# When the last sums of a mixture-of-experts layer take up their shared parts, and when their rows are asked for

## What was changed

On TensorE, the shared parts of group g + 2 are issued after the first parts of group g, for g from 2 to 5, and wait for the product of group g - 2. Before, those of group g + 3 were issued after the first parts of group g, for g from 1 to 4, and waited for the product of group g - 1. On SyncE, the loads of groups 2 and up are issued after all four loads of group 0 have landed.

```diff
@@ block.sync
             for t in range(GT):
                 load_y(0, t, 1, y_first[t])
             for g in range(1, GROUPS):
+                if g == 2:
+
+                    for t in range(GT):
+                        sp.wait_ge(y_first[t], 16)
                 if g >= Y_SLOTS:
                     sp.wait_ge(first_done, g - Y_SLOTS + 1)
                     sp.wait_ge(sum_set, g - Y_SLOTS + 1)
@@ block.tensor
             for g in range(GROUPS):
                 for t in range(GT):
                     first_part(g, t)
-                if g >= 1 and g + 3 < GROUPS:
-                    pe.wait_ge(gated_set, g)
-                    shared_parts(g + 3)
+                if g >= 2 and g + 2 < GROUPS:
+                    pe.wait_ge(gated_set, g - 1)
+                    shared_parts(g + 2)
```

## What the kernel has to compute

```python
x = L0_attn_x                                   # (4, 1024, 256) float32
xn = _layernorm(x)
s = time_mix(xn, ...)                           # the recurrent block, with its own residual

# the feed-forward block on xn, 8 experts of width 128, two for each token
comb = (one_hot(topk_idx, E) * topk_w[..., None]).sum(1)
g = einsum('th,ehi->tei', xn, w_gate)
u = einsum('th,ehi->tei', xn, w_up)
y = einsum('tei,eih->teh', _silu(g) * u, w_down)
routed = einsum('teh,te->th', y, comb)
shared = _silu(xn @ sw_gate) * (xn @ sw_up) @ sw_down

out = x + s * _silu(routed + shared)
```

## Where the time went without the edit

| | us |
|---|---|
| median of 3 runs | 367.68 |
| lowest, highest | 366.14, 368.51 |
| the profiled execution's own time | 367.86 |
| its span | 366.1 |
| VectorE busy | 275.0 |
| TensorE busy (matmuls) | 311.1 |
| last VectorE instruction ends | 357.7 |

### Profiler output for the unedited kernel

One profiled execution on the slowest core, in us unless ns is written; L12 is line 12 of the kernel. 1 busy time (PEld: TensorE's weight loads), 2 busy tenths in 40 slices (PEclk: granted clock), 3 DMA queues, 4 the chain that ended last, 5 costly groups with the idle time before them and its releaser, 6 DMA issues.

```text
span 366.1 us, 6403 instructions
## 1 busy us (share of the span) xinstructions
PE 311.1 (85%) x1663; PEld 233.0 (64%) x1663; DVE 275.0 (75%) x725; ACT 207.0 (57%) x503; POOL 183.1 (50%) x194
## 2 busy tenths in 40 slices
PE   5597989867998999999989999999999998666620
PEld 5375656324555556556558999999999986455510
DVE  4877878999889999999964878878787870343490
ACT  3687887837647746736217777777777650121130
POOL 3214172007787787777023666666666662222270
PEclk9589999995999999999999999999999999687995
DMA  7979995002222222222401667776777723994233
GB/s 244 384 306 315 304 284 155 1 0 101 90 79 80 87 89 87 101 101 94 139 0 47 212 184 238 218 244 184 225 231 221 216 91 119 373 387 176 95 111 118
DMA packets 44097, 61.60 MB, mean 168 GB/s; under 512 B 4637, under 2 KB 35232, under 8 KB 43808
## 3 DMA queue, kind: packets, MB, share of 16 engines
q1 hardware_dynamic: 37152, 44.32, 39.6%
q0 software_dynamic: 6480, 16.85, 12.4%
q10 hardware_dynamic: 432, 0.02, 0.1%
HBM read 30.76 MB, written 31.33 MB: 170 GB/s over the span
## 4 chain that ended last, share of the span: by engine, by line
PE 66%; DVE 15%; ACT 6%; issue 5%; DMA 4%; POOL 2%; SPq 0%; ACTq 0%; DVEq 0%; POOLq 0%
PE bank L1214 18%; PE bank L1121 9%; PE bank L1123 9%; PE bank L1122 8%; PE bank L1332 5%; PE bank L1385 3%; ACT rows L494 3%; PE bank L1380 3%; DVE bank L1073 3%; PE bank L1133 2%; PE bank L1351 2%; DMA wx_lo<-expert_rows 2%; PE bank L1228 2%; DVE rows L1082 2%; PE bank L1179 1%
## 5 line engine op out<-in xcount | busy, mean ns | idle before, releaser
L451 POOL DMA_INDIRECT sorted_rows<-rows,place x64 | 68.2, 1065 | 43.5 <-issue 43.5
L463 POOL DMA_INDIRECT expert_rows<-scratch,dest x71 | 70.0, 986 | 37.9 <-issue 19.9
L1214 PE MATMUL bank<-scratch,wa 128*128 128x512 f32 x96 | 46.2, 627 | 2.7 <-DVE scratch L947 1.8
L1121 PE MATMUL bank<-wx_hi,in_hi 128*128 x142 | 46.2, 325 | 0.3 <-DVE in_lo L1043 0.3
L1123 PE MATMUL bank<-wx_hi,in_lo 128*128 x142 | 40.0, 282 | 0.0
L1122 PE MATMUL bank<-wx_lo,in_hi 128*128 x142 | 39.8, 280 | 0.0
L1043 DVE TENSOR_TENSOR in_lo<-bank,in_hi 128x256 fp32r<-128x256 f32 x71 | 29.9, 421 | 13.0 <-ACT in_hi L680 12.4
L706 ACT ACTIVATE bank<-bank 128x1024 f32<-128x1024 f32 (+1 forms) x9 | 8.2, 913 | 45.3 <-DVE bank L1073 45.3
L1214 PEld LDWEIGHTS bank<-scratch,wa 128*128 128x128 f32 x96 | 18.5, 202 | 23.2 <-issue 21.0
L685 ACT ACTIVATE scratch<-bank 128x128 f32<-128x128 f32 x71 | 19.8, 278 | 23.6 <-PE bank L1123 23.6
L1214 PE MATMUL bank<-xring,wa 128*128 128x512 f32 x64 | 29.7, 597 | 3.1 <-ACT scratch L606 2.3
(11 more groups left out here) (197 smaller groups left out, 861.7 us busy)
## 6 DMA issues: line engine op xcount, KB each, us to landing
sorted_rows<-pad_row SPq DMA_DIRECT2D x1, 9159.0 KB, 33.8
xring<-sorted_rows SPq DMA_DIRECT2D x71, 129.0 KB, 2.6
rows<-x SPq DMA_DIRECT2D x8, 512.0 KB, 8.1
wx_lo<-expert_rows SPq DMA_DIRECT2D x4, 1024.0 KB, 11.3
scratch<-expert_w SPq DMA_DIRECT2D x2, 1536.0 KB, 11.7
wx_hi<-expert_rows SPq DMA_DIRECT2D x3, 1024.0 KB, 14.1
scratch<-x SPq DMA_DIRECT2D x5, 512.0 KB
out<-scratch SPq DMA_DIRECT2D x5, 512.0 KB, 2.9
```

The costliest lines, as they stand in the source:

```text
L451: nc.gpsimd.indirect_dma_start(sorted_rows, bass.IndirectOffsetOnAxis(ap=place[:, t:t + 1], axis=0), rows[:, t, :], None).then_inc(scatter ...
L463: nc.gpsimd.indirect_dma_start(expert_rows, bass.IndirectOffsetOnAxis(ap=dest[:, r:r + 1], axis=0), yring[:, r % YRING, :], None, bounds_c ...
L1121: nc.tensor.matmul(out_ap, hi_l, hi_r, start=first_, stop=False)
L1214: mm = nc.tensor.matmul(bank[:, bank_no, :], wa[:, w, k, d * P:(d + 1) * P], mixed[:, k * GROUP:(k + 1) * GROUP], start=k == 0, stop=k == ...
```

## Measured

The edit saved 3.6% of the run time.

The changed kernel takes 353.72 us (median of 4 runs, 353.18 to 355.75) against 366.96 us before (median of 4, 366.14 to 368.51): a ratio of 0.9642, 95% interval 0.9596 to 0.9688. It is 13.2 us faster. The profiled execution took 355.75 us, its span is 354.0 us.

The account below looks back on a forecast made before the run. A chain through TensorE and VectorE was taken as the bound. First part 2 near 316 us, plus about 5 and 14.7 us, ends first parts near 336 instead of 350; 13.5 us less gives 354 us, range 350 to 360.

Parts of the forecast that it names:

- TensorE and VectorE take turns, and the new order ends that: Last stage: turns of 8.1 and 6.6 us chain both engines; reordered, the product (2.8 us) runs beside TensorE's 3.73 us.
- Transfers don't set the time: Expert-row loads in the last stage: near 388 GB/s until about 333 us, then mostly idle, so not the limit.
- The requests of groups 2 to 5 go out some 2 us later, and the reads still end near 330: SyncE's loads: requests delayed some 2 us, covered by group 1's transfer, with reads still ending near 330 us.
- The wait on SyncE brings group 0's rows to about 311 and group 1's to 313.5: SyncE's loads: group 0's last rows arrive about 311 us instead of 312.6, group 1's 313.5 instead of 315.8.
- First part 2 starts near 316: TensorE, last stage: the first part of group 2 starts near 316 us, the starting point of the summed time.
- Half clock until 320 or 321, full clock from there: TensorE: first part 2 and shared parts 4 take about 5 us; the next eight pieces take 14.7 us at full clock.
- VectorE's remainder stays at 7.6 us: VectorE's sums and products after the last first part take about as long as before, 7.6 us.
- Stores and the end, 8.4 us: End of the kernel, after VectorE's remaining work: stores and the end stay at 8.4 us.
- The strongest rival: Last stage: stream shifts 4 us, first part 2 starts at 320, clock stays half: 369 us; slower by over 1%: 0.02.

## Afterwards

### Why the time came out as predicted, and which steps didn't

**The main cause is that TensorE no longer waits for a product that VectorE can make only after the first parts that TensorE has just issued.** (First part 2 stands here for the first parts of group 2, and so on; a turn is one group's shared parts and first parts, until the next shared parts can start.) Before, the shared parts of group g + 3 came right after the first parts of group g and waited for the product of group g - 1. VectorE makes that product only after the sums of group g, and these need the first parts that TensorE has just finished. So each turn ran through both engines one after the other, with 2.88 us of idle TensorE in each of three turns.

For a given group nothing is different in what it needs: its shared parts take the banks of the group four before it, and wait for that group's product, before and after. The change issues them one group of first parts later. By then the product is done, and VectorE has the newest sums to work on meanwhile. The trace after has no such wait, and a turn fell from 8.1 or 6.6 us to 3.46 us. With the shared parts in their new place but waiting for one product more, the one that VectorE makes after the newest first parts, the kernel took 368.17 us: all of the gain was gone. The change of order on TensorE alone, without the wait on SyncE, took 353.45 us, as little as both together (353.72 us). The wait on SyncE alone took 367.42 us, against 367.85 us for the kernel before in the same runs, a ratio of 0.9993 with an interval of 0.9958 to 1.0029.

**Where the 13.4 us of the trace come from.** From the first request to VectorE's last instruction the trace went from 51.38 to 37.96 us. One kernel splits this difference: it keeps the three waits, but TensorE multiplies by zeros in them and isn't idle. Its stretch is 48.06 us, 3.3 us under the 51.38, and its measured time is 3.2 us under that of the kernel before. That part is the clock, which was at 0.50 behind the first two idle gaps and stays at 1.00 there in that kernel. The other 10.1 us are the waits themselves and VectorE's end: three times 3.04 us from the end of a first part to the start of the shared parts, 9.1 us, and 1.0 us because VectorE has less left when the last first part starts (8.36 us instead of 9.32). Two terms of 0.3 us cancel: group 1's rows came 0.26 us later after the change, and shared parts with no wait ahead of them take 1.73 us instead of 1.83 from their start to that of the next first part, three times.

**Point by point:**

- *TensorE and VectorE take turns, and the new order ends that: right.* The turn was forecast as 3.73 us at full clock and is 3.46, because shared parts without an idle gap ahead of them take 1.73 us in the chain and not 1.99. Two details of this step were misread. The prediction said that the shared parts of groups 4 to 7 would wait for the product of one group earlier, but each waits for the same product as before and is only issued later. And it named first parts 2 and 3 as the ones held up. In the trace before, the three waits stand after first parts 2, 3 and 4. They hold up shared parts 5, 6 and 7, and so first parts 3, 4 and 5. The sum was made from absolute times, so neither entered it.
- *Transfers don't set the time: right for everything behind first part 1.* No matmul after it waited for data. But the reserve is small: group 2's rows landed 0.5 us before first part 2 started (320.5 and 320.96), and group 7's 1.9 us before first part 7 (335.3 and 337.22).
- *The requests of groups 2 to 5 go out some 2 us later, and the reads still end near 330: wrong.* Group 2's request went out 6.76 us after the first one, where it had been 2.26, so 4.5 us later. The last rows landed at 335.3, which is 334.0 on the time scale of the kernel before, whose first request came 1.29 us earlier; there they had landed at 331.9. It cost no time, because of the reserve of 1.9 us.
- *The wait on SyncE brings group 0's rows to about 311 and group 1's to 313.5: wrong.* Counted from the first request that would be 4.7 and 7.2 us. With the wait three traces have 5.73 to 7.07 and 9.14 to 9.87 us, without it three have 5.80 to 6.51 and 9.51 to 9.86. I had blamed the requests of groups 2 to 5 for the late rows, and holding them back shows no effect on either group. With group 1's request held back as well, group 0 had landed after 5.20 us, but group 1 started on TensorE only at 10.62, later than in any other trace. That is one trace: it points to group 1's transfer as part of group 0's delay and doesn't prove it. The Trainium skill, in "DMA: Bandwidth & Descriptors", section "Queues, rings and completion order", says that each DMA engine consumes the descriptors of a ring in order. The traces agree for the requests behind group 1, which delayed neither group visibly. By that order alone group 1's request shouldn't delay group 0 either, and the 0.5 us or more in the one trace without it stay unexplained.
- *First part 2 starts near 316: wrong, and the largest miss.* It started at 320.96, which is 319.7 on the time scale of the kernel before, so 3.7 us late. It follows first part 1, which began when group 1's rows came, 9.77 us after the request where 7.2 was forecast, and took 3.6 us at half clock, where the sum left 2.5 us between the rows at 313.5 and the 316.
- *Half clock until 320 or 321, full clock from there: right.* The granted clock was 0.50 from 316 to 322 (0.50 is 1.2 of 2.4 GHz) and 1.00 from 324 to 342. The mean of 0.90 from 322 to 324 puts the rise at about 322.4, 321.1 on the old scale, by an estimate. First part 2 came later and had less time left at half clock, so first part 2 and shared parts 4 took 4.2 us, not 5. The eight pieces behind them took 13.8 us and not 14.7, as shared parts are shorter. So the late start cost less than its 3.7 us: the last first part ended at 337.7 on the old scale, 2.0 us behind the 335.7 that the terms of the sum give.
- *VectorE's remainder stays at 7.6 us: too high by 1.0.* It was 6.6 us (338.95 to 345.58), since VectorE keeps up with TensorE in every turn and fewer products pile up.
- *Stores and the end, 8.4 us: right* (8.42).

So the forecast of 354 stood on the right mechanism for the gain, but that it came within 0.3 us of the measured 353.72 is luck. Of a start 3.7 us late, 0.8 us were made up by less work left at half clock, 0.9 us by shorter shared parts and 1.0 us by VectorE at the end, none of them foreseen. The other 1.0 us lies within the scatter: single executions of the changed kernel differ by more than the miss, 353.18 to 355.75 us.

**The strongest rival** said that group 0 comes no earlier, first part 2 starts at 320 and the clock stays at half to the end, which makes 369 us. Its first two steps came true: first part 2 started at 319.7 on the old scale. The third didn't. With no idle gap left after first part 1 the granted clock was back at 1.00 from 324 us, and first parts took 1.73 us and not 2.9.

The granted clock by stretches of two microseconds, before the change (the columns are the length of the stretch, then the busy time of TensorE's matmuls and weight loads, VectorE, ScalarE and GpSimd with their counts, then the clock, the DMA share and GB/s):

```profile
326.00:328.00 2.00, 1.29 (x6) 1.12 (x7) 0.65 (x1) 0.57 (x1) 1.27 (x1) 0.96 1.06 391
328.00:330.00 2.00, 2.00 (x6) 1.62 (x5) 0.00 (x0) 0.00 (x0) 0.91 (x1) 0.50 1.04 382
...
336.00:338.00 2.00, 2.00 (x6) 1.62 (x5) 0.00 (x0) 0.00 (x0) 1.19 (x1) 0.50 0.00 0
```

and after it:

```profile
320.00:322.00 2.00, 2.00 (x6) 1.54 (x6) 0.80 (x3) 0.00 (x0) 1.47 (x1) 0.50 0.95 319
...
328.00:330.00 2.00, 2.00 (x11) 1.77 (x10) 1.86 (x3) 1.01 (x1) 0.72 (x2) 1.00 1.05 387
...
336.00:338.00 2.00, 2.00 (x11) 1.77 (x10) 1.34 (x3) 0.68 (x1) 1.16 (x1) 1.00 1.09 385
```

After the change a slice at half clock (320 to 322) and one at full clock (328 to 330) both show 2.00 us of busy TensorE; the counts tell them apart, 6 matmuls and 11. Before the change, the first idle gap ended at 326.71; the clock was still at 0.96 in that stretch and at 0.50 in the busy one behind it. The Trainium skill, in "TensorE: Matmul & The Clock Gate", section "What's actually happening", says that the throttled state is the default and that activity releases it. This case agrees: after the change the clock rose from 0.50 to 1.00 within a run of matmuls without gaps, and with the three waits filled with products of zeros it stayed at 1.00 from 322 us to the last first part.

### What to carry to other kernels

When one engine refills a buffer that another must release, look at which release it waits for. If that release lies behind work which the first engine has only just handed over, the two run one after the other. Issuing the refill one step later in the first engine's order, so that the release it needs is already on its way, puts them side by side at no cost in work, as long as enough buffers stay filled ahead. Here the turn then became the longer of the two engines' own times, 3.46 us of TensorE against 2.8 us of VectorE, and not their sum.

Before a request is held back, read from the landings whether it delays anything. Here the requests that the change held back delayed neither group 0's rows nor group 1's, and group 7's rows came no sooner for it: they landed 26.5 to 27.9 us after the first request in three traces with the wait, 25.6 to 26.8 us in three without.

### What the runs showed that I had not expected

- The same idle gap of 2.88 us was followed by different clocks. In the kernel before, the shared parts behind its three gaps took 2.71, 3.50 and 1.99 us; in the kernel with the wait on SyncE alone, 3.68, 1.99 and 1.99. So one turn of such a kernel differs from another by up to 1.7 us through the clock alone, and the lower clock should be priced from several turns and traces.
- Four waits instead of three, in the kernel with the new place and the additional product to wait for, cost no more than the kernel before: 368.17 against 367.85 us. Its trace has 34.50 us from first part 1 to first part 7, 1.95 more than before, but 8.35 us from there to VectorE's last instruction, 0.97 less, as VectorE has less left to do when the last first part starts.
- While only groups 0 and 1 were in flight (311 to 314 us after the change) the transfers ran at 180 to 303 GB/s, with a DMA share of 0.87 to 1.14, against 382 to 408 GB/s from 322 to 338 us. The kernel before shows the same dip at 310 to 312, with requests of more groups behind them. Its cause stays open.
